# Attention inside a long fused kernel: one set of slot numbers for the tail, the maxima and the projections replaced by another

## What was changed

Only slot numbers change; every instruction stays, and so do all waits. The output projection of the sequence before goes from slots 5 to 10 to slots 4 to 8, the first half of the maxima is turned at slot 9 and copied out at slot 10 (11 and 12 before), the projections q23 and k01 go one slot later, v one slot earlier, and the front of b+3 ends one slot earlier.

```diff
@@ -1540,17 +1540,17 @@
-FRONT_DVE_AT = dict(stats0=6, stats1=6, aggr0=6, aggr1=6, xn0=11, xn1=11, x_low=15)
-FRONT_ACT_AT = dict(rstd_log=7, rstd=7, x_high=14)
-FRONT_PE_AT = 13
-PROJ_PE_AT = dict(q01=2, q23=3, k01=5, k23=8, v=12)
-PROJ_ACT_AT = dict(q01=2, q23=3, k01=5, k23=8, v=12)
-PROJ_DVE_AT = dict(q01=3, q23=4, k01=7, k23=9, v=13)
+FRONT_DVE_AT = dict(stats0=6, stats1=6, aggr0=6, aggr1=6, xn0=11, xn1=11, x_low=14)
+FRONT_ACT_AT = dict(rstd_log=7, rstd=7, x_high=13)
+FRONT_PE_AT = 12
+PROJ_PE_AT = dict(q01=2, q23=4, k01=6, k23=8, v=11)
+PROJ_ACT_AT = dict(q01=2, q23=4, k01=6, k23=8, v=11)
+PROJ_DVE_AT = dict(q01=3, q23=5, k01=7, k23=9, v=12)
 MAXI_SECOND_AT = dict(larger1=0, m1=0, high1=0, low1=0, rows1=2)
-MAXI_FIRST_AT = dict(larger0=8, m0=8, high0=8, low0=8, rows0=12)
-TURN_SECOND_AT, TURN_FIRST_AT = 1, 11
-TAIL_DVE_AT = dict(rec=5, yn=5, out=10)
-TAIL_TURN_AT, TAIL_ACT_AT, TAIL_OUT_AT = 6, 7, 9
+MAXI_FIRST_AT = dict(larger0=8, m0=8, high0=8, low0=8, rows0=10)
+TURN_SECOND_AT, TURN_FIRST_AT = 1, 9
+TAIL_DVE_AT = dict(rec=4, yn=4, out=8)
+TAIL_TURN_AT, TAIL_ACT_AT, TAIL_OUT_AT = 5, 5, 7
 PV_LAG = 3
 FRONT_DVE, FRONT_ACT, PROJ, TAIL_DVE = (list(x) for x in (FRONT_DVE_AT, FRONT_ACT_AT, PROJ_PE_AT, TAIL_DVE_AT))
 MAXI = list(MAXI_FIRST_AT) + list(MAXI_SECOND_AT)
```

## The computation

```python
x = x + attn_a(layernorm(x), ...)      # x is (32, 256, 128); a recurrent layer
x = x + ffn(layernorm(x), ...)         # 8 experts, 2 picked per token
x = x + attn_b(layernorm(x), ...)      # the part that is changed
x = x + ffn(layernorm(x), ...)

def attn_b(x, W_qkv, W_q_lsr, W_k_lsr, lsr_core, W_o):   # H = 16 heads, DH = 8, RANK = 32
    q, k, v = split(x @ W_qkv)                           # each into 16 heads
    ql, kl = q @ W_q_lsr[h], k @ W_k_lsr[h]              # per head, 8 -> 32
    scores = (ql * lsr_core) @ kl.T / sqrt(RANK)         # 256 x 256, causal mask
    y = softmax(scores) @ v
    return y @ W_o
```

## Where the time went without the edit

| | before |
|---|---|
| time, median of 3 runs | 2801.81 us |
| profiled execution, its time | 2798.22 us |
| its span | 2796.5 us |
| busy: TensorE / VectorE / ScalarE / GpSimd | 61% / 71% / 50% / 49% |
| heads done in 1700 to 2100 us (L1809) | 292, or 18.25 sequences, 21.9 us each |

### Its profile

The page is one execution under the profiler, slowest core; times in us unless marked ns, Lnnn a source line. Parts: engine busy times, 40 slices in busy tenths (PEclk is TensorE's granted clock), DMA queues, the critical chain, the costliest instruction groups (busy, mean ns, idle before and its releaser), DMA issues. The chain is left out here.

```text
span 2796.5 us, 57190 instructions
## 1 busy us (share of the span) xinstructions
PE 1709.9 (61%) x14572; PEld 1188.9 (43%) x14573; DVE 1994.3 (71%) x5224; ACT 1397.8 (50%) x3691; POOL 1381.4 (49%) x1493
## 2 busy tenths in 40 slices
PE   2464554645551647766615888888888555867661
PEld 1121111211110526554413777777777452645441
DVE  5878778788763786555565888888888478655556
ACT  3555455555531225444403777777777523544440
POOL 2434344343441007777722666666666501777772
PEclk7686776777765559999966999999999755999996
DMA  0000000000004201111270111111111320111127
GB/s 24 12 12 12 23 11 23 12 12 23 12 12 121 67 3 52 49 50 50 50 199 20 31 35 32 34 32 33 35 32 32 80 56 8 49 49 51 49 49 197
DMA packets 184172, 121.18 MB, mean 43 GB/s; under 512 B 23288, under 2 KB 172704, under 8 KB 183968
## 3 DMA queue, kind: packets, MB, share of 16 engines
q1 hardware_dynamic: 146560, 68.36, 9.3%
q0 software_dynamic: 18432, 37.79, 5.2%
q10 hardware_dynamic: 18976, 12.59, 1.5%
HBM read 65.70 MB, written 44.04 MB: 39 GB/s over the span
## 5 line engine op out<-in xcount | busy, mean ns | idle before, releaser
L1722 POOL TENSOR_TENSOR att_pl<-att_p,att_ph 128x384 f16<-128x384 f32 x512 | 461.4, 914 | 272.1 <-ACT att_ph L1938 265.2
L987 POOL DMA_INDIRECT ffn_xs<-normed,ffn_tokeni x288 | 293.3, 1019 | 383.0 <-DVE ffn_target L1352 148.8
L319 POOL TENSOR_TENSOR sq<-states,qS 128x256 f32<-128x256 f32 x256 | 220.8, 871 | 467.0 <-DVE states L712 259.6
L518 ACT ACTIVATE decayed<-states,alpha 128x64 f32<-128x64 f32 x1024 | 271.4, 336 | 246.0 <-DVE states L712 245.2
L370 PE MATMUL bank<-sq,ident 128*128 128x512 f32 x256 | 240.5, 1108 | 201.6 <-POOL sq L319 201.6
L2020 DVE TENSOR_REDUCE att_mx<-bank 128x3 f32<-128x384 f32 x512 | 282.8, 554 | 91.8 <-PE bank L1779 91.4
L993 POOL DMA_INDIRECT picked<-ffn_ys,ffn_targeti x288 | 291.6, 1013 | 87.7 <-issue 85.6
L1935 ACT ACTIVATE att_p<-bank 128x384 f32<-128x384 f32 x512 | 252.2, 493 | 115.5 <-PE bank L1812 105.0
L1182 ACT ACTIVATE ffn_h<-bank,b_cols 128x256 f32<-128x256 f32 x576 | 226.2, 474 | 167.0 <-PE bank L1084 164.5
L1365 DVE CAST ffn_hh<-ffn_h 128x512 f16<-128x512 f32 x288 | 124.2, 431 | 250.0 <-ACT ffn_h L1182 250.0
L1938 ACT ACTIVATE att_ph<-bank 128x384 f16<-128x384 f32 x512 | 253.6, 495 | 0.0
(11 more groups left out here) (334 smaller groups left out, 5112.0 us busy)
## 6 DMA issues: line engine op xcount, KB each, us to landing
ffn_yg<-picked SPq DMA_DIRECT2D x64, 256.0 KB, 4.7
ffn_x_all<-x SPq DMA_DIRECT2D x16, 512.0 KB, 7.2
normed<-ffn_xn ACTq DMA_DIRECT2D x32, 256.0 KB, 2.3
att_qz<-att_qp SPq DMA_DIRECT2D x256, 32.0 KB, 1.9
ffn_xs<-normed,ffn_tokeni POOLq DMA_INDIRECT x288
picked<-ffn_ys,ffn_targeti POOLq DMA_INDIRECT x288, 2.3
xin<-in_x SPq DMA_DIRECT2D x64, 64.0 KB, 1.9
xres<-in_x SPq DMA_DIRECT2D x64, 64.0 KB, 2.0
```

The costliest lines, as they stand in the source:

```text
L319: nc.gpsimd.tensor_tensor(sq[:, t, :].rearrange("p (h i j) -> p h i j", h=HL, i=D), states[:, t, :].rearrange("p (h i j) -> p h i j", h=HL ...
L518: ins = nc.scalar.activation(decayed[:, 64 * h:64 * h + 64], states[:, (t - 1) % TC, 64 * h:64 * h + 64], ACT.Copy, scale=alpha[p][:, t, h ...
L987: pool.indirect_dma_start(xs[j % AHEAD][:, r, :], None, A["normed"], bass.IndirectOffsetOnAxis(ap=tokeni[:, BR * j + r:BR * j + r + 1], ax ...
L1722: nc.gpsimd.tensor_tensor(pl[:, h % RP, :], p32[:, h % RP, :], ph[:, h % RP, :], ALU.subtract).then_inc(low_done, 1)
```

## Forecast, written ahead of the run

Only waits could change, with TensorE and VectorE both busy about 83 us of 100 and neither full. 2.05 us less, some 0.9 given back, 1.15 net over 31 sequences, about 36 us: 2766 us, range 2740 to 2796.

## Measured

Change in run time: +1.4%.

The changed kernel takes 2840.99 us (median of 6 runs, 2835.7 to 2842.61) against 2801.31 us before (6 runs): a ratio of 1.014, 95% interval 1.0127 to 1.0154. It is slower, by about 40 us.

The account below looks back on a forecast made before the run.

Parts of the forecast that it names:

- The step that the DMA wait would almost go: First score matmul of a sequence: moving the maxima's copy two slots, about 2.7 us, nearly removes TensorE's 2.05 us wait.
- The step that the first turn, one slot behind its chain, would wait 0.5 to 1.4 us: First-half maxima turn, one slot behind VectorE's 1.64 us chain: TensorE waits 0.5 to 1.4 us, only partly lengthening the sequence.
- The term of the second turn: Second-half maxima turn at slot 1, hidden so far under the DMA stall: it will wait too, 0.9 us in full.
- the sum's 0.9 us given back a sequence for both turns: Waits at both maxima turns: some 0.9 us a sequence lost again from the 2.05 us won at the DMA wait.
- The step that VectorE needs about 18.3 us a sequence: VectorE's need in the attention, about 18.3 us a sequence: the step can't fall much below 20 us.
- a case in which the kernel gets slower: Both turns wait in full, 1.4 and 0.9 us, nothing hiding them: about 2810 us; slower by over 0.2% had chance 0.11.

## Afterwards

### Why the prediction was wrong

The main cause first. A sequence begins with the chain of the second half of the maxima, four small VectorE instructions that make them ready for TensorE to turn. In the kernel before, the stall of TensorE for the four DMAs was also the time in which much of this chain ran, with GpSimd idle for want of exponentials. With the stall gone GpSimd works through, each of those small instructions ends only when a GpSimd subtraction of 0.91 us has ended, and the chain grows from 1.60 to 2.95 us in the mean. It stands in VectorE's queue ahead of the next row maxima, so TensorE waits for it, and behind that wait its clock often falls to the lower level. With GpSimd's subtraction shortened to 8 columns in the five slots around that chain, which leaves out the low part of five heads' exponentials, the changed kernel took 2762.5 us instead of 2841.0 us. The same edit in the kernel before left it at 2804.5 us, and in five other slots it left the changed kernel at 2845.8 us. So the change is worth 41.9 us without that meeting, and costs about 40 us with it.

- The step that the DMA wait would almost go was right: 57.1 us became 1.7 us. Its price was half as high again as what came back. The prediction took 2.05 us in each of 31 sequences, 63.6 us, for the wait; the row that it read holds 31.0 us of DMA wait, 1.70 us a sequence, and 6.4 us in which nothing is shown that TensorE waited for. All idle time at the first scores of a sequence went from 64.1 to 22.3 us, 41.8 us less. What stays is mostly the pause at the first sequence of each pass of the loop: five times 3.5 to 3.9 us, 18.7 us. The kernel before has it too, within the stall: its stalls at these five sequences lasted 2.7 to 3.3 us and most others about 1.8 us, and the sequence that the prediction read, 2.81 us idle, was one of the five.
- The projections of k stopped waiting for VectorE (26.3 to 1.1 us), 25.2 us less. The prediction hadn't counted them.
- The step that the first turn, one slot behind its chain, would wait 0.5 to 1.4 us was right: 0.96 us each, 29.9 us.
- The term of the second turn is the step that failed, and with it the sum's 0.9 us given back a sequence for both turns. The prediction foresaw that this turn would wait once the stall didn't hide it, but put the wait at 0.9 us at most, and took only part of the waits as lost. It priced the chain as it ran in the kernel before. The 1.64 us that it read there are the chain of the first half, in which one instruction took 0.86 us and another 0.16 us; this spread of five times between instructions of nearly one size was passed over, and it was the sign that another engine has a hand in them. The second turns waited 1.93 us each in 26 sequences, 50.3 us, and both turns together took 73.5 us more than before, 2.4 us a sequence.
- The step that VectorE needs about 18.3 us a sequence took its busy time as fixed work. It rose from 565.1 to 606.7 us in the attention with the same instructions, since their durations contain the wait for GpSimd.
- The lower clock was left out. It was granted for 47 us of the attention before and for 103 us after, and TensorE's busy time there rose by 20.8 us. With eight extra matmuls put ahead of each second turn, so that TensorE wasn't idle there, the mean granted clock was 0.97 again instead of 0.93 and the kernel took 2829.9 us. So about 11 of the 40 us are the clock's, and likely more: by an estimate up to 25 us, since 14.1 us of the extra matmuls fell into the five sequences that had no wait to fill.

The prediction had a case in which the kernel gets slower, both turns waiting 2.3 us in full, 2810 us. Its kind was right, but its reason, a turn too close to a chain of the old length, wasn't: the chain itself got longer.

The sum over TensorE in the attention closes: 41.8 and 25.2 us of idle time less, 73.5 us more at the turns, 11.4 us more at the front's transposes and 4.3 us more at the tail's, 0.7 us less elsewhere, 21.5 us more in all, and 20.8 us more busy time, 42.3 us. The attention grew by 42.3 us.

One reading of these rows was itself wrong: that the time is lost at the turn, because the turn stands too close to its chain. With the second turn one slot later the turn no longer waited, but the kernel took 2848.7 us. The wait had moved to the score matmuls of the next sequence, 49.9 us, which wait for the row maxima that come behind the chain. The slots of the tail and of the projections are out of it too: with only the first half of the maxima and the front put back, the DMA stall returned (59.7 us), the chain took 1.59 us and the kernel 2805.5 us.

The Trainium skill, on the page "SBUF — State Buffer", section "Who interferes with whom", says that a VectorE instruction with two SBUF inputs contends with a GpSimd instruction that reads SBUF, that casts and tensor_scalar can contend when they use both ports, and that whoever is first keeps the pair for its whole instruction. The traces here agree: tensor_tensor took 0.16 us alone and 0.50 us beside GpSimd, tensor_scalar 0.17 and 0.84, cast 0.20 and 0.86, tensor_tensor with 16 columns 0.23 and 0.86, and the long ones ended just behind a subtraction. Which ports the casts and the tensor_scalar used no run shows. The maxima, which are tensor_reduce and read PSUM, took 0.55 us in all kernels. The section's remark that tensor_reduce does not contend on this chip fits that last number.

Two things stay open. One is why TensorE pauses at the first sequence of each pass of the loop. The trace shows a transfer of 16 KB on the DMA queue marked "instruction" 2.7 to 2.9 us ahead of the end of each of the five pauses and another one 0.3 to 0.9 us behind it, where the others come 5.6 to 13 us apart, so loading of code at the turn of the loop is likely, but no run changed the loop. The other is how the 78 us that the shortened subtraction gained divide between the wait and the clock. TensorE was idle for 50.1 us less at the second turns and busy for 30.1 us less, but the clock alone, brought back by the extra matmuls, gave only 11 us.

### What to carry to other kernels

A stall that is about to be removed is also the time in which other engines ran without each other: list what runs on VectorE and GpSimd in that time, and price it again as if both were busy. Where a small instruction takes 0.2 us in one place and 0.86 us in another of the same trace, look for the engine whose instructions end together with it before taking a mean as its price. A wait that is moved past its slot can come back at the next bound behind it in the same queue; here what had to get shorter was the chain, not the distance. And a pause that hides behind a stall stays when the stall goes, so look for the few stalls that are longer than the rest.

### What the runs showed of the hardware that was not expected

Four VectorE instructions on 8 or 16 columns took 0.77 us together when GpSimd was doing small work or none, and 3.06 us when GpSimd ran subtractions of 128x384 back to back, four times as long; GpSimd's own subtraction stayed at 0.91 us. Pauses of about 2 us on TensorE brought the lower clock level often but not each time: in the stretch behind 12 of 31 pauses in the kernel before, and behind 24 of 31 in the changed one. Extra matmuls in the pauses kept the higher level, with a gain of 11 us over 31 sequences. On that, the Trainium skill, page "TensorE: Matmul & The Clock Gate", section "What's actually happening", says that activity is what releases the lower clock, which this run bears out (0.93 to 0.97).
